# Last edge pass of a graph network kernel: PE makes a group's sums in two halves, placed around the later products of a newer group

## The chip, the cores and the metric

The kernel runs on one core of one Trainium2 chip. The metric is the device time of one execution in microseconds (us), as the median of several runs. PE is TensorE, PEld its weight loads, DVE is VectorE, ACT is ScalarE, POOL is GpSimd and SP is SyncE.

## The reference

Two graph layers over 6250 nodes with 128 features and 100000 edges, sorted by destination. The part that matters here is the second layer:

```
msg_in = concat([x[row], edge_attr])            # 128 + 32 columns
h   = gelu(layernorm(msg_in @ W1 + b1, g1, be1))   # 256 columns for each edge
agg = segment_sum(h @ W2 + b2, col)             # sum over the edges of each destination
u   = gelu(layernorm(concat([x, agg]) @ Wu + bu)) + x
```

A first layer with 16 hidden columns comes before it, and a layernorm follows each layer.

## The kernel before

The kernel has a preparation stage, two passes over the edges for the first layer, a stage that makes a table in DRAM (`tab3`, shown as `tab_x`) with one row of 289 numbers for each node, then the last edge pass (`sum_pass1`), then the update stage. The change touches only PE's program in `sum_pass1`.

The last edge pass works on 98 groups of 1024 edges (8 slots of 128 edges), g = 2k + u, where u picks one of two sets of buffers. For each group:

- SP loads the 1024 source indices (`idx`) and the edge features (`ebuf`).
- POOL issues 8 indirect gathers (L676), each of which fetches 128 rows of the table into `rows`. Before the gathers of group g it waits for the indices and for DVE to be done with the rows of group g-2.
- PE turns the edge features (`turn_edges`, two transposes, L1267), ACT copies them into `eaT` (L1322), and PE multiplies them by the weights (`products`, 8 matmuls of 289 columns, L1279) into four banks. Matmuls of this type take two instructions each, so 8 products are 16 instructions.
- DVE adds rows and products, two slots at a time, into `s` (`add_rows`, four instructions, L1369). Products 4 to 7 reuse the banks of products 0 to 3, so PE waits for DVE's first addition before product 4 and for the second before product 6.
- DVE makes the variances of group g (L1395, L1400, L1403, L1407) and between them scales the rows of group g-1 into `hid` (`scale_rows`, 8 instructions, L1383).
- ACT applies the gelu to `hid` in two parts (L1335).
- DVE makes the one-hot columns of the destinations, `hot` (L1423).
- PE sums the group (`sum_group`, L1291): for each of the two halves of 128 columns, 8 matmuls of `hid` by `hot` gather into one bank, 32 instructions in all.
- DVE adds the bank into `sums` (`add_sums`, L1417).

The engines work on several groups at once. The order on each engine is written out by hand, and each engine runs its instructions in order:

- DVE, in step g: `add_sums` of group g-3, `hot` of g-1, `add_rows` of g with the reciprocal for g-1 in its middle, variances of g with `scale_rows` of g-1 in between.
- PE, in step g: the 8 products of g, `turn_edges` of g+1, the whole of `sum_group` of g-2. At the end of the pass the sums of the last groups follow.
- ACT: the copy of `eaT`, the two gelu parts, the square root for the next group.

Of the kernel before, what the change touches and what calls it, by code (L numbers as in the profile page):

```python
# [34 lines left out]
P = 128  # L35
G = 8
GE = G * P
WIN = 128
# [7 lines left out]
def gnn(nc, x, src, dst, ea, A, out):  # L46
# [8 lines left out]
    HH = H1 // P  # L55
    NG = -(-E // GE)
# [47 lines left out]
    with ctx:  # L104
# [8 lines left out]
        def sem(name):  # L113
            return ctx.enter_context(nc.semaphore(name))
# [42 lines left out]
        banks = [zbanks[b // 2][:, b % 2 * 512:(b % 2 + 1) * 512] for b in range(6)]  # L157
# [5 lines left out]
        def need(eng, s, value):  # L163

            if not isinstance(value, int) or value > 0:
                eng.wait_ge(s, value)
# [10 lines left out]
        def from_one(eng, n):  # L177

            def run(body):
                body(1)  # L180
                with eng.Fori(2, n) as k:
                    body(k)
            return run
# [443 lines left out]
        s_hot = sem("a_hot")  # L627
        s_sum = [sem(f"a_sum{u}") for u in range(2)]
        s_add = [sem(f"a_add{u}") for u in range(2)]
# [4 lines left out]
        s_std, s_norm, s_act, s_c, s_rec = sem("a_std"), sem("a_norm"), sem("a_act"), sem("a_c"), sem("a_rec")  # L634
# [595 lines left out]
        def sum_pass1(rows, ebuf, eaT, s, hid, hot, prod, var, std, rstd):  # L1230
            QB, TB, AB, BETA = range(4), 4, (5, 6), 7


            with nc.Block() as block:
# [25 lines left out]
                def turn_edges(pe, k, u):  # L1260

                    g = 2 * k + u
                    pe.wait_ge(s_ea[u], 16 * k + 16)

                    need(pe, s_eaTsb, g)
                    for h in range(2):
                        last = nc.tensor.transpose(banks[TB][:, h * P:(h + 1) * P], ebuf[u][:, h * P:(h + 1) * P],  # L1267
                                                   ident[:])
                    last.then_inc(s_eaT, 1)

                def products(pe, k, u):

                    g = 2 * k + u
                    pe.wait_ge(s_eaTsb, g + 1)
                    for j in range(G):
                        if j % 2 == 0:
                            need(pe, s_s, G // 2 * g + j // 2 - 1)
                        h, q = divmod(j, P // EC)
                        nc.tensor.matmul(banks[QB[j % len(QB)]][:, 0:RW], eaT[u][q * EC:(q + 1) * EC, h, :],  # L1279
                                         WQ[q * EC:(q + 1) * EC, :], start=True, stop=True).then_inc(s_q, 1)  # L1280

                def sum_group(pe, k, u):

                    g = 2 * k + u
                    pe.wait_ge(s_act, 2 * g + 2)
                    pe.wait_ge(s_hot, g + 1)

                    need(pe, s_add[u], k)
                    for h in range(HH):
                        for j in range(G):  # L1290
                            last = nc.tensor.matmul(banks[AB[u]][:, h * WIN:(h + 1) * WIN],  # L1291
                                                    hid[u][:, j, h * P:(h + 1) * P], hot[u][:, j, :],
                                                    start=j == 0, stop=j == G - 1)
                    last.then_inc(s_sum[u], 1)

                @block.tensor
                def _(pe):
                    turn_edges(pe, 0, 0)
                    for k, u in ((0, 0), (0, 1)):
                        products(pe, k, u)  # L1300
                        turn_edges(pe, k + u, 1 - u)
                    @from_one(pe, NG // 2 - 1)
                    def _(k):
                        for u in range(2):
                            products(pe, k, u)
                            turn_edges(pe, k + u, 1 - u)
                            sum_group(pe, k - 1, u)
                    k = NG // 2 - 1
                    products(pe, k, 0)
                    turn_edges(pe, k, 1)  # L1310
                    sum_group(pe, k - 1, 0)
                    products(pe, k, 1)
                    sum_group(pe, k - 1, 1)
                    sum_group(pe, k, 0)
                    sum_group(pe, k, 1)

                def keep_turned(act, k, u):
                    g = 2 * k + u
# [300 lines left out]
        with ExitStack() as tmp:  # L1619
            def some(n, name, shape, dt=f32):  # L1620
                return [tmp.enter_context(nc.sbuf_tensor(f"{name}{u}", shape, dt)) for u in range(n)]

            rows, idxs = some(RB, "rows0_", [P, G, TW], bf16), some(RB, "idx0_", [P, G], i32)
            hot, lo_hot, comp_hot = (some(RB, "hot0_", [P, G, WIN], bf16), some(OH, "lo_hot", [P, P], bf16),
                                     some(OH, "comp_hot", [P, 2 * HB], bf16))
# [19 lines left out]
        with ExitStack() as tmp:  # L1645
            def two(name, shape, dt=f32):
                return [tmp.enter_context(nc.sbuf_tensor(f"{name}{u}", shape, dt)) for u in range(2)]

            rows, ebuf, eaT = two("rows1_", [P, G, RW]), two("ebuf", [P, G * EC]), two("eaT", [P, 2, P])
            s, hid, hot = two("s", [P, G, RW]), two("hid", [P, G, H1]), two("hot1_", [P, G, WIN])  # L1650
# [30 lines left out]
```

## Time and profile before

| what | value |
|---|---|
| median of 3 runs | 2059.95 us |
| runs | 2055.02, 2059.95, 2069.92 us |
| the profiled execution, its own time | 2061.85 us |
| its span, first to last instruction | 2060.1 us |
| PE, DVE, ACT, POOL busy, share of the span | 77%, 82%, 60%, 69% |
| last edge pass, first gather to the end of the last one | 910.56 to 1919.52 us |

The busy shares are means over stages with different limits. The last edge pass takes about half of the span, and what bounds it is to be read from that stage.

### The profile page before, as it was taken

What the parts mean: (1) busy time and instruction counts of PE and PEld (TensorE: products, weight loads), DVE (VectorE), ACT (ScalarE), POOL (GpSimd) and SP (SyncE); (2) the same over time, 40 slices, a digit from 0 to 9 for tenths busy, and PEclk for the clock granted to TensorE, in tenths of its full rate; (3) what the DMA queues carried; (4) which work ended last, traced back from release to release, by engine and by line L of the source; (5) the groups of instructions that cost most, each with busy time, mean ns of one, the idle gap of its engine ahead of it and who ended that gap; (6) DMA issues with size and microseconds to landing.
All of it is one profiled execution on the core that took longest, in us unless ns stands there. A gap on an engine that the chain in (4) does not pass through costs nothing. (4 is left out here: it accounts for less than half of the span.)

```text
span 2060.1 us, 49873 instructions
## 1 busy us (share of the span) xinstructions
PE 1578.8 (77%) x14090; PEld 1195.2 (58%) x14090; DVE 1687.5 (82%) x6236; ACT 1236.2 (60%) x1890; POOL 1423.1 (69%) x1413
## 2 busy tenths in 40 slices
PE   6888888869888886756777777777777777777796
PEld 5565556656565564534556656556566556566574
DVE  6898989939899996648888888888888888888546
ACT  2788989929899896334555545545555555555313
POOL 2577777727777776557777777777777777777235
PEclk7899999959999998667888888888888888888868
DMA  4100111110011110234444444444444444444101
GB/s 115 17 14 13 15 16 14 14 20 14 13 15 15 16 14 12 70 113 132 128 125 128 128 125 131 130 124 131 124 130 128 125 130 130 125 131 131 38 16 48
DMA packets 122036, 157.44 MB, mean 76 GB/s; under 512 B 59084, under 2 KB 95137, under 8 KB 121859
## 3 DMA queue, kind: packets, MB, share of 16 engines
q0 software_dynamic: 53504, 124.22, 23.6%
q1 hardware_dynamic: 67276, 30.72, 5.7%
q8 instruction: 88, 1.44, 0.3%
q14 instruction: 90, 0.73, 0.1%
q10 hardware_dynamic: 1078, 0.33, 0.1%
HBM read 143.09 MB, written 12.06 MB: 75 GB/s over the span
## 5 line engine op out<-in xcount | busy, mean ns | idle before, releaser
L676 POOL DMA_INDIRECT rows<-tab_x,idx x784 | 755.7, 964 | 267.2 <-issue 234.1
L894 ACT CAST counts<-banks 128x600 bf16<-128x600 f32 x1080 | 629.2, 705 | 77.4 <-PE banks L863 73.7
L863 PE MATMUL banks<-comp_hot,lo_hot 128*128 128x300 bf16 x2160 | 461.9, 299 | 78.2 <-DVE comp_hot L903 61.2
L1279 PE MATMUL banks<-WQ,eaT 32*128 32x289 f32 x1568 | 236.4, 507 | 280.1 <-DVE s L1369 278.7
L903 DVE TENSOR_SCALAR comp_hot<-wide,comp 128x600 bf16<-128x600 f16 x1080 | 398.0, 368 | 0.4 <-issue 0.4
L676 POOL DMA_INDIRECT rows<-tab_p,idx x248 | 279.1, 1125 | 126.7 <-issue 75.3
L1369 DVE TENSOR_TENSOR s<-rows,banks 128x578 f32<-128x578 f32 x392 | 279.9, 752 | 71.5 <-DMA rows<-tab_x,idx 41.5
L1383 DVE SCALAR_TENSOR_TENSOR hid<-s,rstd,bank 128x256 f32<-128x256 f32 x784 | 337.4, 472 | 0.0
L676 POOL DMA_INDIRECT rows<-tab_h,idx x248 | 279.7, 1128 | 80.8 <-issue 75.0
L1279 PEld LDWEIGHTS banks<-WQ,eaT 32*128 32x128 f32 x1568 | 101.2, 202 | 370.2 <-DVE s L1369 356.1
L1335 ACT ACTIVATE hid<-hid 128x1024 f32<-128x1024 f32 x196 | 207.2, 1057 | 174.2 <-DVE hid L1383 174.2
L822 PEld LDWEIGHTS bank<-table,counts 128*128 128x128 bf16 x5292 | 254.8, 97 | 60.2 <-ACT counts L894 2.5
L902 DVE TENSOR_SCALAR lo_hot<-iota,lo 128x128 bf16<-128x128 bf16 x1080 | 276.3, 256 | 13.2 <-issue 5.3
L822 PE MATMUL bank<-table,counts 128*128 128x49 bf16 x5292 | 271.1, 184 | 2.3 <-DVE sumsb L912 2.3
L1291 PE MATMUL banks<-hot,hid 128*128 128x128 f32 x1568 | 250.4, 336 | 2.3 <-ACT hid L1335 2.3
L1291 PEld LDWEIGHTS banks<-hot,hid 128*128 128x128 f32 x1568 | 248.7, 253 | 2.5 <-ACT hid L1335 2.5
L863 PEld LDWEIGHTS banks<-comp_hot,lo_hot 128*128 128x128 bf16 x2160 | 131.2, 97 | 200.9 <-DVE comp_hot L903 132.1
L1291 PE MATMUL bank<-hot,hid 128*128 128x128 f32 x1568 | 235.9, 323 | 2.4 <-ACT hid L1335 2.4
L1291 PEld LDWEIGHTS bank<-hot,hid 128*128 128x128 f32 x1568 | 233.2, 240 | 2.9 <-ACT hid L1335 2.5
L1322 ACT COPY eaT<-banks 128x256 f32<-128x256 f32 x98 | 36.5, 372 | 324.6 <-PE banks L1267 324.6
L1423 DVE TENSOR_SCALAR hot<-iota,rel 128x128 f32<-128x128 bf16 x784 | 165.2, 297 | 0.0
L930 DVE TENSOR_SCALAR hot<-iota,rel 128x128 bf16<-128x128 bf16 x496 | 135.7, 277 | 0.0
(252 smaller groups left out, 1576.3 us busy)
## 6 DMA issues: line engine op xcount, KB each, us to landing
ebuf<-in_edge_attr SPq DMA_DIRECT2D x98, 128.0 KB
rows<-tab_x,idx POOLq DMA_INDIRECT x784
tab_x<-n_tab SPq DMA_DIRECT2D x12, 578.0 KB, 3.8
rows<-tab_p,idx POOLq DMA_INDIRECT x248, 2.5
rows<-tab_h,idx POOLq DMA_INDIRECT x248, 2.7
out<-n_y SPq DMA_DIRECT2D x12, 256.0 KB, 2.3
idx<-in_src SPq DMA_DIRECT2D x160, 4.0 KB, 1.6
tab_p<-table SPq DMA_DIRECT2D x3, 256.0 KB, 3.2
```

The costliest lines, as they stand in the source:

```text
L676: nc.gpsimd.indirect_dma_start(out=rows[u][:, j, :], out_offset=None, in_=table[:, :], in_offset=bass.IndirectOffsetOnAxis(ap=idx[u][:, j: ...
L822: last = nc.tensor.matmul(OUT[:, 0:TC], counts[s][:, a, :], table[:, a, 0:TC], start=a == 0, stop=a == NT - 1)
L863: last = nc.tensor.matmul(Z[slot][:, b * 512:b * 512 + HB], lo_hot[oh][:], comp_hot[oh][:, b * HB:(b + 1) * HB], start=True, stop=True)
L894: nc.scalar.copy(to.rearrange("p (b a) w -> p b a w", b=2), of.rearrange("p b (a w) -> p b a w", w=W)).then_inc(f_act, 1)
L902: nc.vector.tensor_scalar(lo_hot[slot][:], iota[:], lo[:, bass.ds(n, 1)], None, ALU.is_equal)
L903: nc.vector.tensor_scalar(comp_hot[slot][:], wide[:], comp[:, bass.ds(n, 1)], None, ALU.is_equal).then_inc(f_oh, 1)
L1279: nc.tensor.matmul(banks[QB[j % len(QB)]][:, 0:RW], eaT[u][q * EC:(q + 1) * EC, h, :], WQ[q * EC:(q + 1) * EC, :], start=True, stop=True). ...
L1291: last = nc.tensor.matmul(banks[AB[u]][:, h * WIN:(h + 1) * WIN], hid[u][:, j, h * P:(h + 1) * P], hot[u][:, j, :], start=j == 0, stop=j = ...
L1335: nc.scalar.activation(part, part, ACT.Gelu).then_inc(s_act, 1)
L1369: nc.vector.tensor_tensor(out=s[u][:, j:j + 2, :], in0=rows[u][:, j:j + 2, :], in1=pair[:, :, 0:RW], op=ALU.add).then_inc(s_s, 1)
L1383: last = nc.vector.scalar_tensor_tensor(out=hid[u][:, j, :], in0=s[u][:, j, 1:1 + H1], scalar=rstd[:, j:j + 1], in1=banks[BETA][:, 0:H1], ...
L1423: last = nc.vector.tensor_scalar(hot[u][:, j, :], iota[:], rel[:, bass.ds(g * G + j, 1)], None, ALU.is_equal)
```

## The change

PE's work in the pass is the same, in another order. Step g was: products 0 to 7 of g, turning of g+1, sums of g-2 (both halves). It is now: products 0 to 3 of g, the first half of the sums of g-2, products 4 to 7 of g, turning of g+1, the second half of the sums of g-2. The three waits ahead of a group's sums (gelu done, one-hot columns done, bank free) stand before the first half; the signal to DVE is given after the second half. The last groups, which have no newer products, are summed in one go as before. No other engine's program changes.

```diff
-                def products(pe, k, u):
+                def products(pe, k, u, half):
...
-                    for j in range(G):
+                    for j in range(half * G // 2, (half + 1) * G // 2):
...
-                def sum_group(pe, k, u):
+                def sum_group(pe, k, u, h):
 
                     g = 2 * k + u
-                    pe.wait_ge(s_act, 2 * g + 2)
-                    pe.wait_ge(s_hot, g + 1)
-
-                    need(pe, s_add[u], k)
-                    for h in range(HH):
-                        for j in range(G):
-                            last = nc.tensor.matmul(banks[AB[u]][:, h * WIN:(h + 1) * WIN],
-                                                    hid[u][:, j, h * P:(h + 1) * P], hot[u][:, j, :],
-                                                    start=j == 0, stop=j == G - 1)
-                    last.then_inc(s_sum[u], 1)
+                    if h == 0:
+                        pe.wait_ge(s_act, 2 * g + 2)
+                        pe.wait_ge(s_hot, g + 1)
+
+                        need(pe, s_add[u], k)
+                    for j in range(G):
+                        last = nc.tensor.matmul(banks[AB[u]][:, h * WIN:(h + 1) * WIN],
+                                                hid[u][:, j, h * P:(h + 1) * P], hot[u][:, j, :],
+                                                start=j == 0, stop=j == G - 1)
+                    if h == HH - 1:
+                        last.then_inc(s_sum[u], 1)
...
                     for k, u in ((0, 0), (0, 1)):
-                        products(pe, k, u)
+                        products(pe, k, u, 0)
+                        products(pe, k, u, 1)
                         turn_edges(pe, k + u, 1 - u)
+
+                    def step(k, u, more):
+                        products(pe, k, u, 0)
+                        sum_group(pe, k - 1, u, 0)
+                        products(pe, k, u, 1)
+                        if more:
+                            turn_edges(pe, k + u, 1 - u)
+                        sum_group(pe, k - 1, u, 1)
...
                         for u in range(2):
-                            products(pe, k, u)
-                            turn_edges(pe, k + u, 1 - u)
-                            sum_group(pe, k - 1, u)
...
+                            step(k, u, True)
+                    for u in range(2):
+                        step(NG // 2 - 1, u, u == 0)
+                    for u in range(2):
+                        for h in range(HH):
+                            sum_group(pe, NG // 2 - 1, u, h)
```

## Rows read from the trace of the kernel before

**Rows 1.** Busy time of each engine over the last edge pass (with the clock granted).

```profile
911.00:1919.00 1008.00, 730.05 (x4776) 590.45 (x4777) 863.11 (x2502) 513.59 (x577) 754.69 (x784) 0.82 0.47 128
```

**Rows 2.** Waits of DVE in the pass.

```profile
DVE s L1369 <- DMA rows<-tab_x,idx: 41.5, 42, 13.9
DVE sums L1417 <- PE banks L1291: 37.1, 35, 1.7
DVE sums L1417 <- PE bank L1291: 31.1, 30, 1.7
DVE s L1369 <- PE banks L1279: 21.2, 38, 0.8
```

**Rows 3.** Waits of POOL in the pass: total us, times, longest.

```profile
POOL rows L676 <- DMA idx<-in_src: 23.0, 31, 13.9
POOL rows L676 <- DVE s L1369: 10.1, 33, 0.3
```

**Rows 4.** Timeline of POOL: start, duration, idle time before it.

```profile
910.56 1.04 POOL L676 DMA_INDIRECT rows<-tab_x,idx  x1 [13.88 <-DMA idx<-in_src]
...
1486.56 0.95 POOL L676 DMA_INDIRECT rows<-tab_x,idx  x1 [0.31 <-issue]
1490.41 0.95 POOL L676 DMA_INDIRECT rows<-tab_x,idx  x1 [2.90 <-issue]
...
1632.16 0.95 POOL L676 DMA_INDIRECT rows<-tab_x,idx  x1 [0.30 <-issue]
...
1918.57 0.95 POOL L676 DMA_INDIRECT rows<-tab_x,idx  x1 [0.31 <-issue]
```

**Rows 5.** POOL's group in the pass: busy and mean ns, then idle time.

```profile
L676 POOL DMA_INDIRECT rows<-tab_x,idx x784 | 755.7, 964 | 267.2 <-issue 234.1 <-DMA idx<-in_src 23.0 <-DVE s L1369 10.1
```

**Rows 6.** Timeline of all engines over one step and into the next.

```profile
1405.89 0.42 DVE L1417 TENSOR_TENSOR sums<-sums,banks 128x256 f32 x1 [0.71 <-PE banks L1291]
1407.80 1.41 DVE L1369 TENSOR_TENSOR s<-rows,banks 128x578 f32<-128x578 f32 x2
1408.60 1.42 PE L1279 MATMUL banks<-WQ,eaT 32*128 32x289 f32 x8 [2.14 <-DVE s L1369]
1410.22 3.74 PE L1291 MATMUL bank<-hot,hid 128*128 128x128 f32 x32
1414.31 0.95 POOL L676 DMA_INDIRECT rows<-tab_x,idx  x1 [0.30 <-issue]
1414.95 1.06 ACT L1335 ACTIVATE hid<-hid 128x1024 f32<-128x1024 f32 x1 [0.66 <-DVE hid L1383]
1415.17 1.70 DVE L1423 TENSOR_SCALAR hot<-iota,rel 128x128 f32<-128x128 bf16 x8
1417.51 1.42 DVE L1369 TENSOR_TENSOR s<-rows,banks 128x578 f32<-128x578 f32 x2 [0.64 <-DMA rows<-tab_x,idx]
```

**Rows 7.** Timeline of PE, a step whose matmuls are longer.

```profile
1912.38 2.00 PE L1279 MATMUL banks<-WQ,eaT 32*128 32x289 f32 x8 [2.99 <-DVE s L1369]
1914.79 6.05 PE L1291 MATMUL banks<-hot,hid 128*128 128x128 f32 x32
```

**Rows 8.** Timeline of DVE and POOL around a longer gather issue.

```profile
1616.42 0.42 DVE L1395 TENSOR_TENSOR prod<-s,ebuf 128x256 f32<-128x256 f32 x1
1616.47 1.21 POOL L676 DMA_INDIRECT rows<-tab_x,idx  x1 [0.30 <-DVE s L1369]
```

**Rows 9.** Waits of DVE from 1487 to 1632 us, 14 groups.

```profile
DVE s L1369 <- DMA rows<-tab_x,idx: 4.5, 11, 0.9
```

**Rows 10.** Timeline of DVE in the last step of the pass.

```profile
1920.97 0.42 DVE L1417 TENSOR_TENSOR sums<-sums,banks 128x256 f32 x1 [1.60 <-PE banks L1291]
1922.88 1.42 DVE L1369 TENSOR_TENSOR s<-rows,banks 128x578 f32<-128x578 f32 x2
```

**Rows 11.** Busy time of each engine in two stretches of the update stage.

```profile
1946.00:1957.00 11.00, 11.00 (x38) 7.89 (x36) 0.46 (x3) 0.00 (x0) 0.00 (x0) 0.50 0.01 1
1996.00:2002.00 6.00, 6.00 (x39) 4.48 (x38) 4.38 (x23) 2.22 (x5) 2.62 (x2) 1.00 0.16 45
```

More of the change, by code:

```diff
@@ L1304, in _ @@
                         for u in range(2):
-                            products(pe, k, u)
-                            turn_edges(pe, k + u, 1 - u)
-                            sum_group(pe, k - 1, u)
[L1308 to L1315, printed above, removed]
+                            step(k, u, True)
[4 more added lines that the diff above has]
+                            sum_group(pe, NG // 2 - 1, u, h)
                 def keep_turned(act, k, u):
```

## The prediction

> **What bounds the kernel now.** I read the busy time by stretch first, then for the last edge pass the groups by line, the waits of each engine, and the timeline of one step. The pass takes 1008 of the 2060 us. In it DVE is busy 863 us, POOL 755 and PE 730 [rows 1], so the busy shares point to DVE. The waits say something else. DVE waits in the pass: 68.2 us (37.1 + 31.1, in 65 waits) for PE's sums, 21.2 us for PE's products, and 27.6 us (41.5 less the first 13.9) for rows that POOL has ordered [rows 2]. POOL waits for nobody. Its 784 gather issues stand 0.30 us apart in nearly every case, and where DVE is named as the releaser the gap isn't longer than 0.3 us [rows 3], which is the gap it always has. All gaps longer than that are six of about 2.7 us with no releaser (one is shown, they come every 14 groups) [rows 4]. The account closes: from the first issue to the end of the last is 1919.52 - 910.56 = 1008.96 us [rows 4], and 755.7 us of issues and 267.2 - 13.9 = 253.3 us of gaps [rows 5] make 1009.0. So POOL runs from the first gather of the pass to the last with no stop that another engine caused. A group costs it 8 issues, (1009.3 - 6 x 2.4) / 98 = 10.15 us without the six long gaps.
>
> DVE's own chain is shorter. From the start of the first `add_rows` instruction at 1407.80 to the end of the next step's one-hot columns at 1415.17 + 1.70 = 1416.87 it waited for nothing, and that is one whole step: 9.07 us [rows 6]. It then waited 0.64 us for rows. DVE has 10.15 - 9.07 = 1.1 us to spare in each group, and its waits for PE are paid out of that. When a wait is longer, DVE falls behind the rows and catches up later; POOL has two buffers and would notice only a delay of most of a group.
>
> **The change part by part.**
>
> (1) Work. PE has the same instructions and the same waits, in another order; no queue of SP, ACT or POOL is touched. Cost of instructions: 0.
>
> (2) DVE's wait for the sums. Before, the 32 sum instructions come after products and turning: 3.74 us at the high clock level [rows 6], 6.05 at the low one [rows 7]. Now only half of them stand there, 1.9 to 3.0 us less. The longest such wait was 1.7 us [rows 2], so nearly all 68.2 us go. What is late next is the rows: POOL's gathers land 1417.51 - (1414.31 + 0.95) = 2.25 us after the last issue of their group [rows 6], and DVE can't begin before. The idle time moves from ahead of `add_sums` to ahead of `add_rows`. Gain in the loop: 0.
>
> (3) The new place of the first half. It fills PE's idle time before product 4 (2.14 us here [rows 6]; 3.0 in another step [rows 7]). But products 4 to 7 are now queued behind the three waits of the sums, the last of which is the gelu, and DVE's third addition waits for those products. In the step shown the gelu ends at 1414.95 + 1.06 = 1416.01. At the high level the half takes 1.87 us and ends at 1417.88, while a DVE that never waits would finish its first addition at 1416.87 + 0.71 = 1417.58 and need product 5 at 1418.5: delay 0.1 us. At the low level the half takes 3.02 us and a pair of products 1.0 (2.00 for two pairs), so the pair is there at 1420.0: delay 1.6 us, and 0.3 us more for the next pair, 1.9 in all. The mean clock of 0.82 [rows 1] is a share of 0.36 at the low level (1.2 GHz), so the mean chain is 9.07 + 0.36 x 1.9 + 0.64 x 0.1 = 9.8 us, still under 10.15. What hides this is the 1.1 us of POOL's lead. Cost 0; without that cover it would be 0.75 x 98 = 73 us.
>
> (4) POOL's issues, which are the bound, get longer when a certain DVE instruction begins just ahead of them: 1.21 us instead of 0.95 where the multiplication of `s` by `ebuf` (L1395) began 0.05 us earlier [rows 8]. In the whole pass such lengthening is 755.7 - 784 x 0.953 = 8.5 us. It depends on where DVE stands against POOL. When DVE waits for rows in most groups, as from 1487 to 1632 us (11 waits in 14 groups [rows 9]), this instruction keeps meeting an issue: those groups took (1632.16 - 1486.56 - 2.60) / 14 = 10.21 us [rows 4] against 10.15 over the pass. By (2) the changed kernel is in this state all the time: 0.06 x 98 = +6 us. The bounds: -8.5 us if nothing meets any more, and + (0.26 + 0.07) x 98 - 8.5 = +24 if each group has a full hit of L1395 and one of the one-hot columns (0.07 is 1.02 less 0.95, an estimate from the short cases). I take +6, from the stretch that is nearest in kind.
>
> On (4) the Trainium skill, page SBUF — State Buffer, section Who interferes with whom, says that a DVE instruction with two SBUF inputs contends with a GpSimd instruction that reads SBUF. L1395 is of that kind, and the row agrees in sign. By that rule every group would pay in which the two overlap at all, which would move this term toward its upper bound.
>
> (5) The end of the pass. DVE's last `add_rows` begins at 1922.88 after a wait of 1.60 us for the sums [rows 10]. Without that wait it begins when the rows land, 1919.52 + 2.25 = 1921.77: -1.1 us. The chain behind it (additions, scaling, gelu, the sums of the last group in one go) is as before. Bounds: -1.6 (the whole wait) and 0 (if product 4 comes late there).
>
> Sum: 0 + 0 + 6 - 1.1 = +5 us. The profiled execution goes from 2061.85 to 2066.9 us. It lies 1.9 us above the median of the runs, so on that scale the forecast is 2059.95 + 5 = 2065 us.
>
> **The rivals.**
>
> A, DVE is the bound and the time follows its waits: the pass gets 68.2 us shorter, 1992 us. For it speaks DVE's 86% in [rows 1], against it that POOL has no gap that DVE made [rows 3, 5]. The Trainium skill, page Perfetto Trace Analysis, section Identifying the Most-Contended Engine, takes the engine of highest occupancy as the one to optimize first; by that rule this rival would be the forecast. Chance 0.04.
>
> B, slower: PE's granted clock falls, and products 4 to 7, behind gelu and half of the sums, become the bound through DVE. It decides once 9.07 + 1.9x + 0.1(1 - x) is over 10.15, that is, with the low level in more than x = 0.55 of the groups. At x = 0.75 the group takes 10.5 us, +0.37 x 98 = +36 us, 2096 us. PE's idle stretches are cut up by the new order but not made longer (before, 2.1 to 3.7 us), and its work is the same, so I see little that would lower the clock. Chance 0.08.
>
> C, the clock in the update stage. There PE is busy all the time, and one batch of four node tiles takes 11 us at clock 0.50 and 6 us at 1.00 [rows 11]; the profiled execution does four batches at the low level. The new end of the pass leaves PE with another pattern of idle time (the half sums of group 95 end earlier, so PE idles about 4 us before the sums of 96). If the level comes back four batches sooner it is -20 us, 2045; if four later, +20 us, 2085. Chance 0.10, both ways alike.
>
> D, the change does nothing for DVE's waits: the first half is held up by the gelu so long that the second ends as late as before. Then neither (2) nor (4) applies and it stays at 2060 us. The row for the gelu above, 1416.01 against product 4 at about 1417.6, speaks against it. Chance 0.06.
>
> **How the numbers follow.** The forecast has the other 0.72: 2065 us. About 1% (20.6 us) is what a measurement of this kernel can tell from no change. Faster by more: A and a part of C, 0.05. Slower by more: B, half of C that reaches it barely, and the upper end of (4), 0.10. Within 1%: 0.85. The range takes in most of the lower and upper bounds of (4) and the spread of the three runs (-5, +10), with a part of C: 2051 to 2077 us.
>
> **What would show it.** In the profile after, POOL's gaps stay at 0.30 us with the six long ones, and its first to last gather take 1009 to 1020 us. DVE's waits for the sums are nearly gone and its waits for rows are 60 to 100 us in 70 or more waits. The mean of a gather issue goes from 964 to about 970 ns, with more of them over 1.05 us behind L1395. PE's idle time before L1279 falls, and in its place PE waits for the gelu before the first half. DVE's wait for L1279 stays under 50 us. The prediction is wrong if POOL shows gaps that DVE made, or if POOL's first to last gather take less than 1000 us.

## The result, and the profile after

The changed kernel takes 2162.8 us (median of 4 runs, 2160.31 to 2164.72) against 2057.96 us before (median of 4 runs; the 2059.95 us above is that of three): ratio 1.0494, 95% interval 1.0456 to 1.0533. Forecast were 2065 us and no change that can be measured. It became 5% slower.

The profiled execution after took 2164.64 us, its span 2162.9 us, against 2061.85 and 2060.1 before. For the last edge pass follow the busy time by engine, POOL's group, and then the waits of POOL and of DVE, read as in [rows 1], [rows 5], [rows 3] and [rows 2] (the change shifts the line numbers behind PE's program by 6: L1369 is now L1375, L1383 L1389, L1395 L1401, L1417 L1423, L1335 L1341):

```profile
911.00:2021.00 1110.00, 723.54 (x4786) 590.83 (x4786) 850.24 (x2501) 513.19 (x576) 747.83 (x779) 0.79 0.42 116
```

```profile
L676 POOL DMA_INDIRECT rows<-tab_x,idx x784 | 753.5, 961 | 373.7 <-issue 223.2 <-DVE s L1375 135.6 <-DMA idx<-in_src 14.9
```

```profile
POOL rows L676 <- DVE s L1375: 135.6, 85, 2.2
```

```profile
DVE s L1375 <- PE banks L1279: 244.9, 98, 3.1
DVE s L1375 <- DMA rows<-tab_x,idx: 17.5, 2, 14.2
```

Before, POOL had no gap that DVE made. Now it waits for DVE's additions at 85 of 98 groups, up to 2.2 us at a time: 135.6 - 85 x 0.30 = 110 us beyond the gaps that it has anyway. Of DVE's 68.2 us of waits for the sums two are left, 4.9 us at the end of the pass, and in their place stand 244.9 us of waits for the products, one in each of the 98 groups. It waits for rows only in the first two groups (17.5 us, 14.2 of it the first).

The pass as POOL sees it, first and last issue (compare [rows 4]):

```profile
903.85 1.04 POOL L676 DMA_INDIRECT rows<-tab_x,idx  x1 [14.00 <-DMA idx<-in_src]
...
2016.09 0.95 POOL L676 DMA_INDIRECT rows<-tab_x,idx  x1 [0.30 <-issue]
```

From the first issue to the end of the last are 1113.2 us, 104.2 more than the 1009.0 of before. The rest of the difference of the spans is small: the end of the pass behind the last gather is 5.2 us longer (27.4 against 22.2), and this execution came to the pass 6.7 us earlier. 104.2 + 5.2 - 6.7 = 102.7 of 102.8 us.

The timeline of all engines over one step of the changed kernel shows why (compare [rows 6]):

```profile
1408.77 1.42 DVE L1375 TENSOR_TENSOR s<-rows,banks 128x578 f32<-128x578 f32 x2 [2.34 <-PE banks L1279]
...
1408.91 1.95 PE L1291 MATMUL bank<-hot,hid 128*128 128x128 f32 x16
...
1410.79 0.77 PE L1279 MATMUL banks<-WQ,eaT 32*128 32x289 f32 x8
...
1414.30 1.06 ACT L1341 ACTIVATE hid<-hid 128x1024 f32<-128x1024 f32 x1 [0.67 <-DVE hid L1389]
...
1415.60 3.75 PE L1291 MATMUL banks<-hot,hid 128*128 128x128 f32 x16 [4.04 <-ACT hid L1341]
...
1419.28 1.35 PE L1279 MATMUL banks<-WQ,eaT 32*128 32x289 f32 x8
...
1420.69 1.43 DVE L1375 TENSOR_TENSOR s<-rows,banks 128x578 f32<-128x578 f32 x2 [3.06 <-PE banks L1279]
...
1422.87 0.95 POOL L676 DMA_INDIRECT rows<-tab_x,idx  x1 [2.09 <-DVE s L1375]
```

Follow it from DVE's third addition at 1408.77 to the next one at 1420.69. DVE adds, makes variances and scales, until the second gelu part can begin at 1414.30: 5.53 us. Gelu 1.06. PE starts the first half 0.24 us later, and product 4 starts 3.68 us after that. 1.41 us later DVE has product 5. The sum is 11.92 us, and every link waited for the one before it: a loop through DVE, ACT and PE that leads from one group's third addition to the next group's, and in which POOL and the rows don't occur. The step shown is one of the longest. From the start of one first half to the next the steps take 11.0 to 12.1 us, 11.5 on the mean. All of them are longer than POOL's 10.15 us, so the loop is the bound now, and POOL waits.

The same number of instructions, 16, takes 3.75 us as the first half and 1.95 as the second. The busy time in those two stretches (second and first half, with the clock as the last column but two) shows the level:

```profile
1408.90:1410.90 2.00, 2.00 (x22) 1.88 (x21) 1.97 (x4) 1.66 (x2) 0.57 (x1) 1.00 0.53 148
1415.60:1419.30 3.70, 3.70 (x19) 3.48 (x20) 2.03 (x7) 1.36 (x2) 2.79 (x4) 0.50 0.45 114
```

PE sat idle for 4.04 us before the first half, waiting for the gelu, and runs it at the low level (1.2 GHz); the second half of the group before ran at the high one (2.4 GHz). The mean over the pass hides that: 0.79 against 0.82. The forecast had priced the half by that mean. The Trainium skill, page TensorE: Matmul & The Clock Gate, section HAM oscillation — how this bites in real kernels, describes idle stretches between bursts of matmuls that bring the clock back to half rate, so that each burst begins there. This trace agrees: clock 0.50 behind 4.04 us of idle time.

The update stage is as before [rows 11], with the same low start:

```profile
2049.00:2060.00 11.00, 11.00 (x38) 7.98 (x37) 0.73 (x4) 0.00 (x0) 0.00 (x0) 0.50 0.01 1
```

### The profile page after: what moved, and what is told of

It reads as the page before. It is cut to its first block and busy times, and to the rows that moved or that the text cites. A ratio compares the mean times of both kernels' runs of the same rounds, so it can differ in the third digit from the quotient of the medians.

```text
span 2162.9 us, 49879 instructions
## 1 busy us (share of the span) xinstructions
PE 1568.7 (73%) x14090; PEld 1193.6 (55%) x14090; DVE 1674.8 (77%) x6236; ACT 1235.2 (57%) x1890; POOL 1418.4 (66%) x1413
## 5 line engine op out<-in xcount | busy, mean ns | idle before, releaser
L676 POOL DMA_INDIRECT rows<-tab_x,idx x784 | 753.5, 961 | 373.7 <-issue 223.2
L1375 DVE TENSOR_TENSOR s<-rows,banks 128x578 f32<-128x578 f32 x392 | 277.8, 749 | 263.4 <-PE banks L1279 244.9
L1291 PE MATMUL banks<-hot,hid 128*128 128x128 f32 x1568 | 268.8, 343 | 190.5 <-ACT hid L1341 190.5
L1291 PE MATMUL bank<-hot,hid 128*128 128x128 f32 x1568 | 267.4, 342 | 190.3 <-ACT hid L1341 190.3
L1291 PEld LDWEIGHTS banks<-hot,hid 128*128 128x128 f32 x1568 | 254.7, 254 | 211.7 <-issue 198.2
L1291 PEld LDWEIGHTS bank<-hot,hid 128*128 128x128 f32 x1568 | 253.4, 253 | 211.3 <-issue 202.9
L1341 ACT ACTIVATE hid<-hid 128x1024 f32<-128x1024 f32 x196 | 207.1, 1057 | 236.6 <-DVE hid L1389 236.6
L1389 DVE SCALAR_TENSOR_TENSOR hid<-s,rstd,bank 128x256 f32<-128x256 f32 x784 | 337.7, 473 | 0.0
L1279 PE MATMUL banks<-WQ,eaT 32*128 32x289 f32 x1568 | 189.2, 556 | 17.2 <-DVE s L1375 15.8
```

Of the source, the lines that this page charges most:

```text
L676: nc.gpsimd.indirect_dma_start(out=rows[u][:, j, :], out_offset=None, in_=table[:, :], in_offset=bass.IndirectOffsetOnAxis(ap=idx[u][:, j: ...
L1341: nc.scalar.activation(part, part, ACT.Gelu).then_inc(s_act, 1)
L1375: nc.vector.tensor_tensor(out=s[u][:, j:j + 2, :], in0=rows[u][:, j:j + 2, :], in1=pair[:, :, 0:RW], op=ALU.add).then_inc(s_s, 1)
L1389: last = nc.vector.scalar_tensor_tensor(out=hid[u][:, j, :], in0=s[u][:, j, 1:1 + H1], scalar=rstd[:, j:j + 1], in1=banks[BETA][:, 0:H1], ...
```

## The experiments

Theory 1, as the step above reads: the loss is a closed loop in which the half at the low clock level stands between the gelu and product 4, and it costs only what it is beyond POOL's 10.15 us. Rivals: the wait for the gelu in that place does the harm whatever stands behind it; or each instruction in that place costs its own time; or any work in that place does it, gelu or not. Each run was timed beside the kernel before, of 2058 to 2059 us.

**The waits alone.** All sum instructions go back to the end of the step; the three waits stay ahead of product 4.

```diff
...
                         products(pe, k, u, 0)
-                        sum_group(pe, k - 1, u, 0)
+                        sum_waits(pe, k - 1, u)
                         products(pe, k, u, 1)
                         if more:
                             turn_edges(pe, k + u, 1 - u)
+                        sum_group(pe, k - 1, u, 0)
                         sum_group(pe, k - 1, u, 1)
```

> The three waits of the sums (gelu, one-hot, bank) stay between product 3 and product 4, but all 32 sum instructions come after the turning, as before the change. Theory 1 (a closed loop: DVE's scaling, gelu, half of the sums at the low clock level, products 4 and 5, DVE's third addition; in the changed kernel 11.3 us for a group against 10.15 that POOL needs): without the 3.6 us of the half the loop is 7.7 us, POOL bounds again, 2055 to 2070 us. Theory 2 (the wait for the gelu alone holds up products 4 to 7, whatever work stands behind it): stays at 2140 us or more.

Measured: 2057.2 us, ratio 1.0007 (0.9972 to 1.0042). The wait for the gelu costs nothing by itself. PE's timeline is that of before: product 4 waits for DVE, not for the gelu.

```profile
1403.80 1.42 PE L1279 MATMUL banks<-WQ,eaT 32*128 32x289 f32 x8 [2.15 <-DVE s L1380]
```

**Work that waits for nothing.** The sums are at the end as before the change; between product 3 and 4 stand 8 matmuls of the same size on constants.

```diff
                         products(pe, k, u, 0)
-                        sum_group(pe, k - 1, u, 0)
+                        for _ in range(G):
+                            nc.tensor.matmul(banks[AB[u]][:, 256:384], ident[:], ident[:], start=True, stop=True)
                         products(pe, k, u, 1)
                         if more:
                             turn_edges(pe, k + u, 1 - u)
+                        sum_group(pe, k - 1, u, 0)
                         sum_group(pe, k - 1, u, 1)
```

> The sums are back where they were, behind the turning, in one go; between product 3 and 4 stand 8 matmuls of the same size on constants (16 instructions), into unused columns, which wait for nothing. Theory 1: they run as soon as product 3 is done, while DVE is busy elsewhere, so they are on no loop: 2055 to 2075 us. Rival (PE's work in that place delays product 4 by its own length, gelu or not): near 2160 us.

Measured: 2055.79 us, ratio 0.9989 (0.9951 to 1.0027). Such work is over before DVE's first addition, so product 4 still waits 2.12 us for DVE:

```profile
1408.98 0.77 PE L1279 MATMUL banks<-WQ,eaT 32*128 32x289 f32 x8
1409.68 2.05 PE L1308 MATMUL banks<-ident 128*128 128x128 f32 x16
1413.85 1.42 PE L1279 MATMUL banks<-WQ,eaT 32*128 32x289 f32 x8 [2.12 <-DVE s L1377]
```

Neither the wait nor the work does harm alone in this place. Here work stands in the loop only when it has to wait for the gelu.

**The clock.** The changed kernel, with fillers in PE's idle time: matmuls whose results nobody reads.

```diff
                         products(pe, k, u, 0)
+                        for _ in range(16):
+                            nc.tensor.matmul(banks[AB[u]][:, 256:512], iota[:], iota[:, :].unsqueeze(1).broadcast_to(
+                                (P, 2, WIN)), start=True, stop=True)
                         sum_group(pe, k - 1, u, 0)
```

> The changed kernel with 16 matmuls of 256 columns, bf16, into unused columns of the sum bank, put ahead of the waits of the first half, in PE's idle time of 4.0 us. Nobody reads them. Theory 1: PE's idle time is what brings the low clock to the first half (0.50 to 0.54 in the changed kernel, 3.5 to 3.8 us for it). With the fillers it runs at the high level in some 1.9 us, the loop is 9.6 us and the time goes to 2055 to 2080 us. Rival (the position behind the gelu costs it, not the clock): 2150 us or more, and more still if the fillers themselves are in the way.

Measured: 2052.82 us, ratio 0.9982 (0.9943 to 1.0022). More work for PE took away the whole loss. PE's timeline, and under it the busy time and clock of one of its steps:

```profile
1411.41 0.77 PE L1279 MATMUL banks<-WQ,eaT 32*128 32x289 f32 x8
1412.11 1.92 PE L1308 MATMUL bank<-iota 128*128 128x256 bf16 x16
1415.65 2.02 PE L1291 MATMUL bank<-hot,hid 128*128 128x128 f32 x16 [1.62 <-ACT hid L1344]
1418.57 1.42 PE L1279 MATMUL banks<-WQ,eaT 32*128 32x289 f32 x8 [0.89 <-DVE s L1378]
```

```profile
1403.00:1414.00 11.00, 9.03 (x75) 6.86 (x72) 9.68 (x30) 5.83 (x7) 8.56 (x9) 1.00 0.48 131
```

The idle time before the first half is 1.62 us in place of 4.04, the half takes 2.02 us in place of 3.75, and product 4 waits for DVE again. DVE's waits for products fall from 244.9 us to 5.4, and it waits for rows 96 times instead. So what lifts the loop over POOL's pace is the low level: in the step shown above 1.7 us on the half, and 0.6 us on the two products behind it, which DVE had 1.41 us after the start of product 4. Where the clock was high again by then, it took 0.83 us:

```profile
961.16 0.77 PE L1279 MATMUL banks<-WQ,eaT 32*128 32x289 f32 x8
...
961.99 1.42 DVE L1375 TENSOR_TENSOR s<-rows,banks 128x578 f32<-128x578 f32 x2 [2.35 <-PE banks L1279]
```

**How much work in the loop.** The first half split by slots: n of its eight slots between product 3 and 4, the rest at the end.

```diff
-                        sum_group(pe, k - 1, u, 0)
+                        sum_group(pe, k - 1, u, 0, range(0, n))
                         products(pe, k, u, 1)
                         if more:
                             turn_edges(pe, k + u, 1 - u)
+                        sum_group(pe, k - 1, u, 0, range(n, G))
                         sum_group(pe, k - 1, u, 1)
```

With n = 4:

> Only the first four slots of the first half (8 instructions in place of 16) stand between product 3 and product 4, behind the same three waits; the rest comes at the end. Theory 1: the loop is shorter by half of 3.6 us, 11.3 - 1.8 = 9.5 us, under POOL's 10.15, so the time returns to 2055 to 2070 us. Rival (each sum instruction in that place costs its own time, with no threshold): half of the loss remains, about 2110 us.

With n = 6:

> Six of the eight slots of the first half (12 instructions) stand between product 3 and product 4, the rest at the end. Theory 1 (a closed loop of 11.4 us against POOL's 10.15, which counts only beyond that bound): the loop is a quarter of 3.6 us shorter, 10.5 us, so 0.35 us for each of some 92 groups is lost, about 2090 us. Rival (each instruction in that place costs its own time; already against the run with four slots): three quarters of the loss, about 2136 us. If the loop is under the bound: 2057 us.

With n = 7:

> Seven of the eight slots of the first half (14 instructions) between product 3 and 4, the rest at the end. Six slots cost nothing, eight cost 104 us. A cost that grows from a threshold: a low group of 11.9 us with eight slots is 11.5 with seven, and if each group is low that is 1.3 us over POOL for 90 groups, 2060 + up to 110 us; if every other group is at the high level, as with six slots, the mean of 11.5 and some 9.7 lies near 10.6, about 2100 us, or POOL's two buffers take it up and it is 2058 us. Only the first of these is a loop that holds itself already with seven.

| slots between | median us | ratio to before | interval |
|---|---|---|---|
| 4 | 2056.79 | 1.0008 | 0.9976 to 1.0040 |
| 6 | 2053.95 | 0.9986 | 0.9948 to 1.0023 |
| 7 | 2104.0 | 1.0223 | 1.0155 to 1.0290 |
| 8 (the change) | 2162.8 | 1.0494 | 1.0456 to 1.0533 |

The cost begins between 6 and 7 slots, which speaks against a price for each instruction from the first. My 2090 us for six slots were a miss: I took every group for a low one. PE's timeline of that run shows high and low steps in turn in one stretch, and high ones alone in another (the last row):

```profile
1399.83 1.57 PE L1291 MATMUL bank<-hot,hid 128*128 128x128 f32 x12 [0.95 <-ACT hid L1342]
...
1409.09 2.90 PE L1291 MATMUL banks<-hot,hid 128*128 128x128 f32 x12 [2.93 <-ACT hid L1342]
...
1420.32 1.58 PE L1291 MATMUL bank<-hot,hid 128*128 128x128 f32 x12 [0.93 <-ACT hid L1342]
```

```profile
1078.99 1.58 PE L1291 MATMUL banks<-hot,hid 128*128 128x128 f32 x12 [2.93 <-ACT hid L1342]
```

After 0.95 us of idle time the 12 instructions take 1.57 us; after 2.93 us they take 2.90 in one place and 1.58 in another, so the length of the idle stretch alone doesn't say the level. Of the 93 such parts that the trace has whole 27 took 2.9 us and 61 took 1.6. A step that is late by the low level is made good in the next (11.2 us from the start of the slow part to the next one, 9.3 from the fast one), and POOL's two buffers take it up: POOL's gaps where DVE is named stay at 0.3 us. With eight slots no step makes it good, as none of the 93 halves was shorter than 2.75 us.

For seven slots 2104 us are close to the 2100 that I had for high and low steps in turn, but by luck: the trace has no such turns. Its 14 instructions take from 1.80 to 3.35 us, 2.82 on the mean, nearly always in part at the low level.

**Does the slow loop hold itself?** Fillers only in groups 2 to 33 (`step` takes the number of fillers as its last argument).

```diff
-                    @from_one(pe, NG // 2 - 1)
+                    @from_one(pe, 17)
                     def _(k):
+                        for u in range(2):
+                            step(k, u, True, 16)
+                    with pe.Fori(17, NG // 2 - 1) as k:
                         for u in range(2):
                             step(k, u, True)
```

> The changed kernel with the 16 fillers of the run before only in groups 2 to 33; groups 34 to 97 are the changed kernel as it is. Theory 1a (the slow loop holds itself: a long group lets PE idle 4 us before the half, the idle time brings the low level, the low level makes the group long; started from the pace of POOL it doesn't begin): the second part keeps 10.15 us for a group, 2055 to 2065 us. Theory 1b (eight slots in that place are over the bound by themselves at the level that PE has without fillers): it falls back within a few groups, 11.4 us for each of the last 64, about 2130 us.

Measured: 2130.21 us, ratio 1.0307 (1.0249 to 1.0364), the number of theory 1b, that eight slots are over the bound by themselves. PE's timeline where the fillers end:

```profile
1271.32 2.02 PE L1291 MATMUL bank<-hot,hid 128*128 128x128 f32 x16 [1.62 <-ACT hid L1347]
...
1281.63 3.75 PE L1291 MATMUL banks<-hot,hid 128*128 128x128 f32 x16 [3.38 <-ACT hid L1347]
```

The very first half without fillers has 3.38 us of idle time before it and takes 3.75 us. The loop needs no slow start; already at POOL's own pace the half behind that idle time runs at the low level.

**Another place for the half.** Behind product 5 in place of product 3.

```diff
-                    for j in range(half * G // 2, (half + 1) * G // 2):
+                    for j in range(0, 6) if half == 0 else range(6, G):
```

> The whole first half stands between product 5 and product 6 in place of between 3 and 4. There the gelu is long done: products 4 and 5 wait for DVE's first addition, which comes after it. Theory 1 (what counts is when the products behind the half are ready for DVE): products 6 and 7 are ready only 1.9 to 3.6 us after product 5, DVE's fourth addition waits for them 1.5 to 3.3 us, so a group takes 10.6 to 12.4 us: 2100 us or more, up to 2270. Rival (only the gelu at the head of the half does harm): 2050 to 2065 us.

Measured: 2361.16 us, ratio 1.1440 (1.1392 to 1.1489): the direction of theory 1, and 90 us beyond its upper end. The half comes after DVE's first addition there, so the gelu is long done, and DVE waits for products 6 and 7:

```profile
1401.28 1.33 PE L1279 MATMUL banks<-WQ,eaT 32*128 32x289 f32 x4 [4.68 <-DVE s L1375]
1402.54 3.78 PE L1291 MATMUL banks<-hot,hid 128*128 128x128 f32 x16
1406.25 1.09 PE L1279 MATMUL banks<-WQ,eaT 32*128 32x289 f32 x4
...
1407.42 0.76 DVE L1375 TENSOR_TENSOR s<-rows,banks 128x578 f32<-128x578 f32 x1 [3.98 <-PE banks L1279]
```

The step shown is 1414.98 - 1401.28 = 13.7 us (the next group's product 4 starts at 1414.98). I had 3.3 us as the highest wait; it is 3.98 for one addition and 0.68 for the one before it. So the harm doesn't need the gelu at the head of the half: here the half stands between two of DVE's additions and holds up the second.

**The update stage.** Rival C was about its start: 4.2 us without work for PE, then four batches at the low level [rows 11]. The kernel before the change, with 8 matmuls of 512 columns behind the last sums:

```diff
                     sum_group(pe, k, 1)
+                    for _ in range(8):
+                        nc.tensor.matmul(banks[0][:], iota[:], iota[:, :].unsqueeze(1).broadcast_to((P, 4, WIN)),
+                                         start=True, stop=True)
```

> The kernel before the change, with 8 matmuls of 512 columns (bf16, nobody reads them) on PE after the last sums of the pass, in the bank of product 0. The update stage begins after 4.2 us of PE idle time and runs its first four batches at the low level, 11 us each in place of 6. Theory (that idle time sets the level): with it cut to some 2.5 us the stage runs at the high level from its start, 15 to 20 us less: 2040 us. Rival (the level is lost anyway at the stage's start): 2059 us, with 1 us more for the fillers.

Measured: 2049.84 us, ratio 0.9948 (0.9915 to 0.9982), about half of what I expected. PE was still idle for 3.66 us, because the fillers themselves held up the end of the pass: from the end of the last sums to the start of the stage are 5.4 us against 4.2. The stage still began at the low level, but left it in its third batch. The second version has 4 of them there and 8 in the step between pass and update stage (`end_round`):

```diff
             with nc.Block() as block:
+                @block.tensor
+                def _(pe):
+                    for _ in range(8):
+                        nc.tensor.matmul(banks[0][:], iota[:], iota[:, :].unsqueeze(1).broadcast_to((P, 4, WIN)),
+                                         start=True, stop=True)
+
                 @block.vector
```

> As the one before, with 4 such matmuls at the end of the pass and 8 in the step between pass and update stage, where PE had nothing to do, so that no stretch of PE idle time there is over some 2.5 us and the fillers are in nobody's way. Theory: 2038 us. Rival: 2058 us.

Measured: 2036.25 us, ratio 0.9856 (0.9813 to 0.9899), faster than both kernels. PE's timeline around the step between, and the busy time of the stage's start, now at clock 1.00:

```profile
1944.10 1.89 PE L662 MATMUL banks<-iota 128*128 128x512 bf16 x8 [0.64 <-PEq L1240]
1947.13 1.03 PE L1513 MATMUL bank<-iota 128*128 128x512 bf16 x4 [1.14 <-PEq L651]
```

```profile
1948.00:1954.00 6.00, 6.00 (x37) 4.46 (x36) 0.69 (x4) 0.00 (x0) 0.00 (x0) 1.00 0.01 3
```

**Both.** The changed kernel with 16 fillers in each group and the fillers at the end (the 8 in `end_round`, as above, are left out here).

```diff
                         products(pe, k, u, 0)
+                        for _ in range(16):
+                            nc.tensor.matmul(banks[AB[u]][:, 256:512], iota[:], iota[:, :].unsqueeze(1).broadcast_to(
+                                (P, 2, WIN)), start=True, stop=True)
                         sum_group(pe, k - 1, u, 0)
...
                             sum_group(pe, NG // 2 - 1, u, h)
+                    for _ in range(4):
+                        nc.tensor.matmul(banks[0][:], iota[:], iota[:, :].unsqueeze(1).broadcast_to((P, 4, WIN)),
+                                         start=True, stop=True)
```

> The changed kernel with 16 fillers in each group and the fillers around the end of the pass (4 behind the last sums, 8 in the step before the update stage). If POOL bounds the pass with either order of PE, this is as fast as the kernel before the change with the fillers at its end: 2036 us, ratio 0.985 to the kernel before. If the new order is worth something of its own once the clock is held up: under 2030 us.

Measured: 2041.78 us, ratio 0.9889 (0.9841 to 0.9938), an interval that overlaps that of the run before. With the clock held up, the new order gains nothing: POOL bounds the pass either way. Its issues are even 7.4 us longer in all than without the new order and its fillers (first this run, then the one before), and its first to last gather take 1014.7 us against 1008.4:

```profile
L682 POOL DMA_INDIRECT rows<-tab_x,idx x784 | 763.0, 973 | 266.0 <-issue 218.2 <-DMA idx<-in_src 25.3 <-DVE s L1387 22.6
```

```profile
L682 POOL DMA_INDIRECT rows<-tab_x,idx x784 | 755.6, 964 | 267.1 <-issue 236.9 <-DMA idx<-in_src 19.9 <-DVE s L1378 10.4
```

## Why the prediction was wrong

**What bounded the kernel before: right.** POOL's pace of 10.15 us set the pass. Runs that gave PE more work, moved its waits or took DVE's waits away (waits alone, free work, fillers, 4 and 6 slots) all lie within 0.2% of the kernel before.

**(2) DVE's waits for the sums go and bring nothing: right, but not with the wait that I named in their place.** They fell from 68.2 us to 4.9. What is late next is not the rows, as I wrote, but the products of the third addition. With fillers it is the rows (127.3 us of waits), and the time is that of before.

**(3) The new place of the first half: the step that failed.** I had the mechanism, the half behind the gelu and in front of product 4, a delay of 0.1 us at the high level and 1.9 at the low one, and I called it rival B, decided once more than 0.55 of the groups are at the low level. Then I weighted the delay with the share of the low level over the whole pass, 0.36, as if the level of the half were drawn by chance. It is not: the half now comes right behind PE's longest idle stretch. Of the 93 halves that the trace has whole none ran at the high level throughout; their granted clock is 0.50 to 0.70, 0.56 on the mean. That is a share of 0.88 at the low level, in place of 0.36, while the clock's mean over the pass only went from 0.82 to 0.79. I also wrote that the idle stretches are cut up but not made longer; the one before the half is 3.9 us on the mean (380.8 us in 97 waits of PE, below), the longest in the step. The two rows of before had shown the pattern: product 4 to 7 took 1.42 us after 2.14 us of idle time [rows 6] and 2.00 after 2.99 [rows 7].

```profile
PE banks L1291 <- ACT hid L1341: 190.5, 49, 4.7
PE bank L1291 <- ACT hid L1341: 190.3, 48, 4.2
```

Two sizes were off as well. I took 3.02 us for the half at the low level, half of the 6.05 in [rows 7], which was a row of mixed levels; at the low level throughout it takes 3.75 (32 of the 93), and 3.45 on the mean. And DVE's delay is 244.9 / 98 = 2.5 us, not 1.9. Rival B at a share of 1 would have given (9.07 + 1.9 - 10.15) x 98 = +80 us by my numbers; +104 were measured.

**(4) The longer issues: not reached, and not what decided.** In the changed kernel DVE waits for products in place of rows, so the state that I priced is not there, and POOL's issues are even shorter, 753.5 us in all against 755.7. Where DVE does wait for rows in most groups, POOL's issues are longer than those of [rows 5] by 0.1 us (four slots, 74 such waits), 3.3 us (the changed kernel with 16 fillers, 96 waits, its gather group below) and 7.3 us (both fillers, 96 waits), so the size of +6 is possible and not settled. The upper bound of +24 is reached nowhere, because not every overlap costs: of the issues of before that L1395 overlapped, those grew where it began 0.05 to 0.28 us ahead, to 1.21 us at 0.05 and 0.97 at 0.28, and all others took 0.95 or 0.96.

```profile
L676 POOL DMA_INDIRECT rows<-tab_x,idx x784 | 759.0, 968 | 265.3 <-issue 229.7 <-DVE s L1378 18.3 <-DMA idx<-in_src 17.3
```

Its first to last gather take 1010.6 us against 1009.0.

**(5) The end of the pass: wrong sign.** DVE comes to the last `add_rows` late by the loop: it begins 6.4 us after the end of the last gather, against 3.4 before [rows 10]. Its third addition then waits 2.08 us for the products. Together that is the 5.1 of the 5.2 us by which the end is longer, not 1.1 shorter.

```profile
2023.48 1.41 DVE L1375 TENSOR_TENSOR s<-rows,banks 128x578 f32<-128x578 f32 x2
...
2027.08 1.42 DVE L1375 TENSOR_TENSOR s<-rows,banks 128x578 f32<-128x578 f32 x2 [2.08 <-PE banks L1279]
```

**The rivals.** A is refuted: with DVE's waits for PE nearly gone (fillers, 10 us in place of 89) nothing is gained, so the engine of highest occupancy was not the bound. B is what happened, with a mean clock that fell by only 0.03, where I had tied it to a fall. C did not decide this change, but its mechanism is real and worth 1.4% when used. Rival D is out, since the waits for the sums did go.

What stays open: what sets the level behind idle stretches of the same length, as in the run with six slots; whether the update stage's low start could end earlier by some other means than fillers, and what else sets the spread of some 30 us among runs of one kernel.

## What to carry to other kernels

When work is moved into an idle stretch of PE, price it at the clock level that holds right behind that stretch, not at the mean of the pass. When it brings a wait with it, follow the instructions queued behind it around the loop until they come back to the wait, and compare that loop with the engine that bounds now: below it the move is free, above it every microsecond counts. And a busy share says nothing on the bound; gaps that no other engine causes do.

## What the runs showed of the hardware

- The same 16 sum instructions take 2.02 us after 1.62 us of PE idle time and 3.75 us after 3.38 or 4.04 us. With 12 instructions it is 1.57 after 0.95, and after 2.93 it is 2.90 or 1.58.
- An issue of a gather takes 0.95 us on POOL, and up to 1.21 us when DVE's multiplication L1395 began 0.05 to 0.28 us ahead of it.
- Adding 16 useless matmuls (1.92 us) to each step of a kernel that lost 104 us made it 5% faster.
- The update stage, in which PE is busy without a break, still ran its first four batches at clock 0.50 (11 us each) after 4.2 us of idle time, and at 1.00 (6 us each) from its start when the last idle stretch before it was 1.14 us. By the medians that is worth 23 us of 2059.
